# Fourier-mode loads with ky outermost, and transfers of 17 and 33 partitions split

### Which function is being tuned?

```python
# layer 0: KY = 16 modes along the width, 32 along the height
X_ft = rfft2(gn(x));  y = einsum(X_ft[low modes], fw0 / fw1)
x = x + silu(irfft2(y) + gn(x) @ W_res + b_res)
# layer 1: KY = 17 modes along the width, 32 along the height
Xf = rfftn(gn(x));    y = einsum(kernel[x, y], Xf[low modes])
x = x + irfftn(y)
```

### What was edited?

The modes of layer 0 lie in memory by channel group first, and a load takes a group's 32 partitions with ky as its outermost dimension and the plane (real, imaginary) inside it; before, the plane was outermost. The partitions in SBUF change order with it, and so does the table `inv_w0`. Pieces of a row are loaded in another order, all 16 loads of a sample are issued at one point. The loads of 17 partitions in layer 1 become 16 and 1, and each store of 33 partitions becomes 32, with the last row of both halves of a chunk in a third store. The waits on the counts follow.

```diff
-        inv[:, :lay.KYR] = np.concatenate([m * np.cos(pw), -m * np.sin(pw)], 0)
+        inv[:, :lay.KYR] = np.stack([m * np.cos(pw), -m * np.sin(pw)], 0 if n else 1).reshape(lay.KYR, W)
@@ Inverse
-    LOADS = 4
+    PIECES = ((0, slice(0, ROWS)), (LOW, slice(0, ROWS)), (ROWS, slice(1, 1 + LOW - ROWS)), (LOW + ROWS, slice(ROWS - 1, ROWS)))
+    LOADS = 4 * len(PIECES)
-        for g in tiles:
-            src = self.y_dram[:, b, :, g]
-            y = self.y[lay.GP * g:lay.GP * g + lay.KYR]
-            for dst, rows in (...):
-                sp.dma_start(y[:, dst:dst + rows.stop - rows.start], src[:, :, rows]).then_inc(self.loaded, 16)
+        for g in range(lay.NG):
+            src = self.y_dram[g, :, b].rearrange("i y r c -> y i r c")
+            y = self.y[lay.GP * g:lay.GP * (g + 1)]
+            for dst, rows in self.PIECES[pieces]:
+                eng.dma_start(y[:, dst:dst + rows.stop - rows.start].rearrange("p r c -> p (r c)"),
+                              src[:, :, rows].rearrange("y i r c -> y i (r c)")).then_inc(self.loaded, 16)
@@ pixels0
-    MODES_IN = {5: (0, 1), 6: (2, 3)}
+    STORES = 16 * (BLK + 1)
+    MODES_IN = 5
@@ t_store
                     for a in range(BLK):
-                        sp.dma_start(t_dram[b][:, BLK * n + a], ts[RP * a:RP * a + ROWS, n % 2]).then_inc(t_stored[n % 2], 16)
+                        sp.dma_start(t_dram[b][0:ROWS - 1, BLK * n + a], ts[RP * a:RP * a + ROWS - 1, n % 2]).then_inc(t_stored[n % 2], 16)
+                    sp.dma_start(t_dram[b][ROWS - 1, BLK * n:BLK * (n + 1)], ts[ROWS - 1:P:RP, n % 2]).then_inc(t_stored[n % 2], 16)
@@ SyncE, first loads: G.load(sp, 0, slice(0, 2)); ScalarE: G.load(act, 0, slice(2, 4))
@@ InverseWhole.load
-                eng.dma_start(self.y[first:first + lay.KY, samples].rearrange("p b r c -> p b (r c)"),
-                              self.y_dram[i, samples, :, g].rearrange("b y r c -> y b (r c)")).then_inc(loaded, 16)
+                for ky in (slice(0, lay.KY - 1), slice(lay.KY - 1, lay.KY)):
+                    eng.dma_start(self.y[first + ky.start:first + ky.stop, samples].rearrange("p b r c -> p b (r c)"),
+                                  self.y_dram[i, samples, ky, g].rearrange("b y r c -> y b (r c)")).then_inc(loaded, 16)
@@ build
-    y0 = scratch("y0", [RI, B, L0.KY, L0.NG, ROWS, L0.CG])
+    y0 = scratch("y0", [L0.NG, RI, B, L0.KY, ROWS, L0.CG])
```

More of the change, by code:

```diff
@@ L629, in __init__, with load @@
         self.tick = t.sem("g_tick")
-    LOADS = 4
-    def load(self, sp, b, tiles):
+    PIECES = ((0, slice(0, ROWS)), (LOW, slice(0, ROWS)), (ROWS, slice(1, 1 + LOW - ROWS)), (LOW + ROWS, slice(ROWS - 1, ROWS)))
+    LOADS = 4 * len(PIECES)
+    def load(self, eng, b, pieces=slice(0, 4)):
         lay = self.lay
         if not is_first(b):
-            sp.wait_ge(self.summed, lay.RR * HALF * b)
-        for g in tiles:
-            src = self.y_dram[:, b, :, g]
-            y = self.y[lay.GP * g:lay.GP * g + lay.KYR]
-            for dst, rows in ((0, slice(0, ROWS)), (ROWS, slice(1, 1 + LOW - ROWS)), (LOW, slice(0, ROWS)), (LOW + ROWS, slice(ROWS - 1, ROWS))):
-                sp.dma_start(y[:, dst:dst + rows.stop - rows.start], src[:, :, rows]).then_inc(self.loaded, 16)
+            eng.wait_ge(self.summed, lay.RR * HALF * b)
+        for g in range(lay.NG):
[4 more added lines that the diff above has]
+                              src[:, :, rows].rearrange("y i r c -> y i (r c)")).then_inc(self.loaded, 16)
     def round(self, b, half, r):
@@ L654, in tensor @@
         lay = self.lay
-        pe.wait_ge(self.loaded, 16 * self.LOADS * lay.NG * (b + 1))
+        pe.wait_ge(self.loaded, 16 * self.LOADS * (b + 1))
         free = lay.NG * (self.round(b, half, r) + 1) - 4
@@ L801, in t_store @@
                     for a in range(BLK):
-                        sp.dma_start(t_dram[b][:, BLK * n + a], ts[RP * a:RP * a + ROWS, n % 2]).then_inc(t_stored[n % 2], 16)
+                        sp.dma_start(t_dram[b][0:ROWS - 1, BLK * n + a], ts[RP * a:RP * a + ROWS - 1, n % 2]).then_inc(t_stored[n % 2], 16)
+                    sp.dma_start(t_dram[b][ROWS - 1, BLK * n:BLK * (n + 1)], ts[ROWS - 1:P:RP, n % 2]).then_inc(t_stored[n % 2], 16)
                 def u_load(b, w):
-                    sp.wait_ge(t_stored[0], 16 * (PER * b + UNIT * (w + 1)))
-                    sp.wait_ge(t_stored[1], 16 * (PER * b + UNIT * (w + 1)))
+                    sp.wait_ge(t_stored[0], STORES * (PER * b + UNIT * (w + 1)) // 2)
+                    sp.wait_ge(t_stored[1], STORES * (PER * b + UNIT * (w + 1)) // 2)
                     if w == 0 and not is_first(b):
@@ L827, in body @@
                             load(v, ahead)
-                        if s in MODES_IN and new is not None:
-                            G.load(sp, new, MODES_IN[s])
+                        if s == MODES_IN and new is not None:
+                            G.load(sp, new)
                         if not (first and n == 0):
@@ L832, in body @@
                         xt_next(b, n, 1)
-                G.load(sp, 0, range(0, lay.NG, 2))
+                G.load(sp, 0, slice(0, 2))
                 for m in range(TSLOTS):
@@ L902, in _ @@
             def _(act):
-                G.load(act, 0, range(1, lay.NG, 2))
+                G.load(act, 0, slice(2, 4))
                 G.first_scalar(act)
@@ L916, in t_copy @@
                     if not (isinstance(n, int) and n < 2):
-                        act.wait_ge(t_stored[s % 2], 16 * PER * b + 16 * UNIT * half + 32 * (s // 2))
+                        act.wait_ge(t_stored[s % 2], STORES // 2 * PER * b + STORES // 2 * UNIT * half + STORES * (s // 2))
                     nc.scalar.activation(ts[:, s % 2], tp[:], ACT.Copy).then_inc(t_copied, 1)
@@ L1064, in tensor @@
             pe.wait_ge(self.cleared, 1)
-            pe.wait_ge(self.loaded[0], 16 * RI * lay.NG)
+            pe.wait_ge(self.loaded[0], 16 * 2 * RI * lay.NG)
         else:
-            pe.wait_ge(self.loaded[1], 16 * RI * lay.NG)
+            pe.wait_ge(self.loaded[1], 16 * 2 * RI * lay.NG)
         free = lay.NG * (self.round(b, half, r) + 1) - 4
@@ L1205, in build @@
     t1 = scratch("t1", [B, ROWS, W, C])
-    y0 = scratch("y0", [RI, B, L0.KY, L0.NG, ROWS, L0.CG])
+    y0 = scratch("y0", [L0.NG, RI, B, L0.KY, ROWS, L0.CG])
     y1 = scratch("y1", [RI, B, L1.KY, L1.NG, ROWS, L1.CG])
     x1 = scratch("x1", [B, PER, P, J, WC * C])
-    by_row = lambda a: a.rearrange("i b y g r c -> (i b) y g r c")
     with Tiles(nc, "k") as t:
@@ L1226, in build @@
             forward0(nc, d, L0, k, arena, x, x_loaded, d["x"], spectrum, sq, wt)
-            mix_modes(nc, L0, "m0", k, sq, spectrum, by_row(y0), wt)
+            mix_modes(nc, L0, "m0", k, sq, spectrum, y0.rearrange("g i b y r c -> (i b) y g r c"), wt)
         with Tiles(nc, "x1") as tx:
@@ L1232, in build @@
                         t1.rearrange("b r (v p) c -> b v p r c", p=P), spectrum, sq)
-                mix_modes(nc, L1, "m1", k, sq, spectrum, by_row(y1), Weights1(nc, d["w1"]))
+                mix_modes(nc, L1, "m1", k, sq, spectrum, y1.rearrange("i b y g r c -> (i b) y g r c"), Weights1(nc, d["w1"]))
             pixels1(nc, L1, k, Stream(tx, x1), 0, y1, out)
```

### What did one profiled run look like?

How to read it: one execution, slowest core, us unless ns; L and a number is a source line. 1 busy time by engine, 2 the same in 40 slices (tenths; PEclk the granted TensorE clock), 3 DMA queues, 4 the chain that set the end, 5 groups by cost and what they waited for, 6 DMA issues and landing times. The chain is left out here.

```text
span 2629.5 us, 55250 instructions
## 1 busy us (share of the span) xinstructions
PE 2181.4 (83%) x22630; PEld 1421.2 (54%) x22630; DVE 1442.6 (55%) x1213; ACT 1132.5 (43%) x1697; POOL 900.1 (34%) x388
## 2 busy tenths in 40 slices
PE   5999997368998988899898989985372999999994
PEld 1565566356676766767676666764231444433341
DVE  5887785345655656465564656653231544454442
ACT  6787683145645556465564646551110111101110
POOL 5786682025544445455454545560000000000000
PEclk8999997578999999999899999995555555555555
DMA  9998896268989989899898989995725999999998
GB/s 391 347 359 322 303 357 248 70 227 340 384 316 365 392 294 397 337 370 362 329 389 316 400 323 375 389 392 184 238 96 202 405 425 426 426 426 426 425 426 377
DMA packets 186200, 892.41 MB, mean 339 GB/s; under 512 B 34198, under 2 KB 57528, under 8 KB 101336
## 3 DMA queue, kind: packets, MB, share of 16 engines
q1 hardware_dynamic: 177288, 886.13, 85.9%
q10 hardware_dynamic: 8656, 2.57, 0.4%
HBM read 598.41 MB, written 290.20 MB: 338 GB/s over the span
## 5 line engine op out<-in xcount | busy, mean ns | idle before, releaser
L951 POOL TENSOR_TENSOR b_x<-b_x,b_sl 128x1024 f32<-128x1024 f32 x256 | 603.2, 2367 | 763.6 <-DMA b_x<-in_x 429.2
L970 DVE TENSOR_REDUCE b_part<-b_q 128x64 f32<-128x1024 f32 x256 | 499.3, 1961 | 151.0 <-ACT b_q L911 146.7
L884 PEld LDWEIGHTS b_z<-k_wscaled,b_xt 128*128 128x128 f32 x4096 | 566.7, 200 | 23.3
L884 PE MATMUL b_z<-k_wscaled,b_xt 128*128 (+1 forms) x4096 | 567.5, 284 | 0.0
L1105 PE MATMUL p_z<-p_g,k_inv_h 33*128 33x512 f32 x1024 | 475.0, 1090 | 96.3 <-DVE x_x L1181 94.9
L1181 DVE TENSOR_TENSOR x_x<-x_x,p_z 128x1024 f32<-128x1024 f32 x256 | 308.2, 1220 | 400.5 <-DMA x_x<-x 206.4
L934 ACT ACTIVATE b_sl<-b_z 128x512 f32<-128x512 f32 x512 | 303.2, 595 | 429.2 <-PE b_z L884 378.3
L680 DVE SCALAR_TENSOR_TENSOR b_g<-b_g,k_signs,b_pg 34x512 fp32r<-34x512 f32 x256 | 188.9, 751 | 342.2 <-ACT b_g L675 339.3
L703 PE MATMUL b_z<-b_g,k_inv_h 98*128 98x512 f32 x512 | 258.8, 505 | 103.5 <-ACT b_sl L934 81.3
L1105 PEld LDWEIGHTS p_z<-p_g,k_inv_h 33*128 33x128 f32 x1024 | 146.2, 314 | 339.4 <-DVE x_x L1181 222.0
L1086 ACT ACTIVATE p_g<-p_pg 128x512 f32<-128x512 f32 x128 | 76.0, 597 | 581.9 <-PE p_pg L1078 499.1
(11 more groups left out here) (72 smaller groups left out, 1347.0 us busy)
## 6 DMA issues: line engine op xcount, KB each, us to landing
w_arena<-in_x SPq DMA_DIRECT2D x128, 1024.0 KB, 6.2
b_xt<-in_xt SPq DMA_DIRECT2D x256, 512.0 KB, 12.1
b_x<-in_x SPq DMA_DIRECT2D x128, 1024.0 KB, 11.8
x<-b_x SPq DMA_DIRECT2D x128, 1024.0 KB, 14.0
x_x<-x SPq DMA_DIRECT2D x128, 1024.0 KB, 22.1
out<-x_x SPq DMA_DIRECT2D x128, 1024.0 KB, 24.1
m_w<-in_w SPq DMA_DIRECT2D x17, 1024.0 KB, 6.3
t<-b_ts SPq DMA_DIRECT2D x256, 66.0 KB
```

What stands on the lines that cost most here:

```text
L884: mm = nc.tensor.matmul(z[:, i % 2, c * P:(c + 1) * P], xt[:, m % TSLOTS, j, c * P:(c + 1) * P], k["wscaled"][:, b], start=False, stop=Tru ...
L951: nc.gpsimd.tensor_tensor(here, here, sl[:, J * a:J * (a + 1)], ALU.add).then_inc(added, 1)
L970: nc.vector.tensor_reduce(part[:, BLK * (s % SUB) + a], q[:, a].rearrange("p j (w c) -> p c (j w)", c=C), AX.X, ALU.add).then_inc(reduced, 1)
```

### What were the times without the change?

| what | value |
|---|---|
| median of three runs | 2632.01 us (2630.93 to 2642.23) |
| profiled execution, its own time | 2631.27 us |
| its span | 2629.5 us |
| PE / DVE / ACT / POOL busy | 83% / 55% / 43% / 34% |
| moved by DMA | 892.41 MB, mean 339 GB/s |
| `b_y<-y` on SyncE's queue | x60 of 66.0 KB, x30 of 62.0 KB, x30 of 2.0 KB |
| `p_y<-y` | x4 of 490.9 KB, x4 of 70.1 KB |
| `t<-b_ts` | x256 of 66.0 KB |
| `x_x<-x` and `out<-x_x` | x128 of 1024.0 KB each |
| first PE instruction of `pixels0` on the modes; wait before it | at 535.1 us; 33.5 us, for DMA `b_y<-y` |
| DMA share at 1920:1940, 1940:1960, 1960:1980, 1980:2000 | 0.07, 0.07, 0.06, 0.26 |
| DMA share at 912:924, 924:929, 929:940, 940:950 | 0.87, 0.80, 0.59, 0.88 |
| first issue of `pixels1` | at 1890.95 us |

### What happened to the run time?

Run time went down by 6.2%.

The changed kernel takes 2472.86 us (median of 4 runs, 2462.27 to 2475.83) against 2633.22 us of the kernel before: ratio 0.9378, 95% interval 0.9342 to 0.9413. That is about 160 us less; 130 were forecast, and the time lies in the forecast's range of 2468 to 2545 us, 5 us from its fast end.

What follows compares the result with a forecast made beforehand. The prediction took transfers to bound `pixels1`, with PE nearly as busy as DMA in `pixels0`. Its terms, 78 + 38 + 10 + 4 = 130 us, gave 2632 - 130 = 2502 us, 8 times in 10 between 2468 and 2545.

Steps and rivals of the forecast that it cites:

- The large loads at the start of `pixels1`: Start of `pixels1`: four 17-partition loads, each on one engine, pass in about 5 us once spread, saving about 78 us.
- Two engines for the mode loads of layer 0: `pixels0`: an outermost dimension of two probably gives two engines, keeping them about 15 us a sample against 2 us spread.
- 38 + 10 us: `pixels0` mode loads: 38 us from seven samples at 5 to 6 us each, about 10 us from the first wait.
- The seven later samples: `pixels0`: 5 to 6 us gained in each of seven samples, 38 us in all.
- PE will take back part: `pixels0`: PE, busy 179 of 200 us, cuts the gain from about 8 to 5 to 6 us a sample.
- The start of `pixels0`: First mode loads of `pixels0`: they end a 33.5 us wait on PE, of which about 10 us should go.
- the share lost in the four stretches next to the loads: `pixels0`, beside the mode loads: DMA share lost there is worth about 8 us a sample.
- The 33-row stores: 33-partition stores, small at 66 KB: evening them out gives perhaps 4 us, and their third issue is hidden.

### Why was the prediction right on direction and size class, and where it missed?

**The large loads at the start of `pixels1`: right.** The prediction read four loads of 17 partitions, whose issue held SyncE for 68 us at a DMA share of 0.07 and 27 GB/s, as the work of one DMA engine, and gave 78 us for spreading them. With this split alone the kernel took 2563.7 us, 71 us less than before (ratio 0.9732), the stage fell from 738.6 to 666.9 us, and the hold from 68.14 to 9.55 us. Two of the four issues lasted 19.00 us each in the kernel before (start, length in us):

```profile
1937.90 19.00 SPq L1049
1956.94 19.00 SPq L1049
```

490.9 KB in 19.00 us is 26.5 GB/s, one sixteenth of the 426 GB/s of the steady part. The stage is bound by its bytes before and after (426 GB/s, share 1.01), so the hole was paid in full. The few us under 78 probably lie in the start that remains: from 1840 to 1860 us of the changed kernel the engines are busy (1.02) but move 229 GB/s.

The Trainium skill, "DMA: Bandwidth & Descriptors", section "Why a DMA increments its semaphore by 16 and not by 1", says that a transfer uses the largest number of engines up to 16 that divides the slowest dimension (other than one of size 1) of both its source and its destination. By that rule 17 partitions get one engine, 16 get all; the trace's 0.07 and 26.5 GB/s agree.

**Two engines for the mode loads of layer 0: right in kind.** The prediction took an outermost dimension of two (real, imaginary) for two engines. With only that dimension put back in the changed kernel, layout and number of loads kept, it took 2547.4 us, 75 us more, and the DMA share during one sample's loads was 0.39 where it was 0.97. By the same rule of that page of the Trainium skill the dimension of two gives two engines; the traces show a spread and a confined case, but no engine by its number.

**What that is worth: too small, 38 + 10 us forecast, 96 measured with the stores of 33 rows, for which 4 more were forecast.** From the first mode load to the second mixing `pixels0` took 1299.8 us and takes 1203.5. (The second mixing, for which nothing was forecast, took 10 us longer in the profiled execution.) Two terms failed.
- The seven later samples were given 5 to 6 us each, because "PE will take back part" of the 8 us of lost DMA share: PE was busy for 179 of 200 us. It didn't. In the changed kernel PE is busy for 187 of 200 us, and at a clock of 0.97 where it was 0.92: it had room for the faster transfers, and part of its slowness had come with its own pauses. The mode loads of successive samples lay 156.2 us apart and lie 145.4 us apart now, so a sample gained 10.8 us; seven of them are 76 us, and with 19 at the start that gives 95 of the 96 us. (The prediction took a sample as 147 us, which its sum did not use.)
- The start of `pixels0` was given 10 us. PE's first instruction on the modes came 25.9 us after the first load's issue in the kernel before and 7.2 us after it in the changed one: 19 us.

**The cause, stated outright.** In these kernels a transfer whose outermost dimension is 2 or 17 runs on few of the sixteen DMA engines (one, at 26.5 GB/s, for 17). The engine that issues is held in its program order until those few have taken it (68.14 us for four such loads), and the others run dry meanwhile (share 0.07). In `pixels0` the time lost follows the hold of the issuer: SyncE was held for some 23 us a sample and is for some 12 now, 11 us less, and a sample became 10.8 us shorter. The prediction had the imbalance and the hold side by side and put its price on the share lost in the four stretches next to the loads; but the loss goes on after the hold. With plane outermost put back, PE was busy for 2.5 us of the 12 behind a hold: the store of row sums that stands behind the mode loads in SyncE's program was late, ScalarE waited 8.0 us for it and PE 10.8 us for ScalarE. That a hold does it without confined loads is borne out by the changed kernel with 40 loads in place of 16 a sample, spread over all engines: SyncE was held 28 us a sample, 16.9 us more than in the changed kernel, each sample took 16.9 us longer, and the whole 121 us longer. (Smaller packets have an unknown part in that.) Moving the issue to ScalarE with plane outermost left the time at 2546.4 us, the hold sitting on ScalarE, in single issues of up to 8.5 us; with ky outermost it gave 2444.1 us.

**The 33-row stores: right that they are small.** 4 us were forecast for splitting the stores of 33 rows into 32 and the last. Split alone, they took the kernel to 2628.9 us, ratio 0.9971 (0.9948 to 0.9994), some 8 us less, and `pixels0` itself from 1299.8 to 1290.8 us. Part of the 10.8 us a sample, about 1 us, is theirs.

**Open:** how much two overloaded engines would cost with no issuer held; in each run with that shape something was held. With the loads on ScalarE the 1 MB loads of x landed in 12.2 us (median) with plane outermost and in 11.8 us with ky outermost, so no large delay of other transfers shows there; what shows is that the modes came late, for which PE waited 22 us in the seven later samples. How the 19 us of the start divide between slower loads and a held issuer is open too.

### What carries over to other kernels?

Where a DMA's issue takes far longer than its neighbours' (19 us beside 0.3 to 0.6) or the DMA share drops to about one sixteenth (0.07), look at the outermost dimension of both sides and make it a multiple of 16: cut 17 into 16 and 1, put ky before the plane. Then count the time in which the issuing queue is held at one go: during a hold of some 12 us the DMA engines still had work (share 0.97), and each us beyond it, up to 28, cost about one. Look also at what stands right behind the held issues in the program: here it was a store that another engine waited for. Mode loads with ky outermost issued by ScalarE, spread over twelve of its steps, gave another 29 us here.

### What was not expected of the hardware?

- Forty well-spread loads cost more than sixteen confined ones: with 0.59 us for an issue (median) and 28.9 us for all forty, the share fell to 0.49; the kernel took 121 us more than the changed one, against 75 us for sixteen loads with plane outermost.
- A load of at most 66 KB held ScalarE for 8.50 us with plane outermost; with ky outermost issuing one took 0.55 us (median).
- Engines with a share of 1.02 moved only 229 GB/s for 20 us in the start of `pixels1`, against 425 in the next 20. No run explains it.
